# A gated delta rule without its state: products between two chunks, and a rearranged chain of decays

**Trace summary.** How to read it: one execution, slowest core, us unless ns; L and a number is a source line. 1 busy time by engine, 2 the same in 40 slices (tenths; PEclk the granted TensorE clock), 3 DMA queues, 4 the chain that set the end, 5 groups by cost and what they waited for, 6 DMA issues and landing times. The chain is left out here.

```text
span 2856.9 us, 80959 instructions
## 1 busy us (share of the span) xinstructions
PE 2723.1 (95%) x34198; PEld 1688.1 (59%) x34198; DVE 1829.7 (64%) x5116; ACT 1315.4 (46%) x3201; POOL 548.5 (19%) x690
## 2 busy tenths in 40 slices
PE   6999999999999999999999889999999999986998
PEld 3565655656555565555656556666666666653466
DVE  5565555556556555565656537888888988886533
ACT  3343343434334343343434226666766676774131
POOL 1222212122221222222122132132131221200020
PEclk9999999999999999999999889999999999998999
DMA  5010110110101101101101100000000000001341
GB/s 186 23 36 12 31 46 20 31 29 20 43 17 32 35 13 31 35 13 31 46 2 32 61 31 1 13 7 7 13 1 13 13 2 13 2 1 62 144 185 67
DMA packets 96777, 99.97 MB, mean 35 GB/s; under 512 B 38177, under 2 KB 84385, under 8 KB 95265
## 3 DMA queue, kind: packets, MB, share of 16 engines
q1 hardware_dynamic: 96256, 94.27, 10.3%
q0 software_dynamic: 160, 0.52, 0.0%
HBM read 89.93 MB, written 4.85 MB: 33 GB/s over the span
## 5 line engine op out<-in xcount | busy, mean ns | idle before, releaser
L202 PE MATMUL dr_p<-x_t,dr_w_g 128*128 128x512 f32 x1536 | 742.0, 610 | 11.0 <-DMA dr_w_g<-in_w_in 7.6
L1259 ACT ACTIVATE xa_probs<-xa_probs,xa_low 128x256 f32<-128x256 f32 x1024 | 430.2, 497 | 18.2 <-DVE xa_low L1426 13.8
L202 PEld LDWEIGHTS dr_p<-x_t,dr_w_g 128*128 128x128 f32 x1536 | 268.9, 191 | 227.8 <-issue 217.6
L1191 PEld LDWEIGHTS xa_t<-ident,xa_probs 128*128 128x128 f32 x2048 | 224.6, 141 | 159.3 <-ACT xa_probs L1259 97.8
L1191 PE MATMUL xa_t<-ident,xa_probs 128*128 128x128 f32 x2048 | 286.0, 280 | 21.8 <-ACT xa_probs_t L1265 15.3
L636 DVE SCALAR_TENSOR_TENSOR dr_acc<-dr_p,dr_taps,dr_acc 128x510 f32<-128x510 f32 (+2 forms) x384 | 285.2, 743 | 23.4 <-ACT dr_acc L494 15.5
L1426 DVE CUSTOM_DVE_ANT_0 xa_probs<-xa_s,xa_mask 128x256 f32<-128x256 f32 x512 | 209.6, 409 | 77.5 <-PE xa_s L1178 77.5
L1265 ACT ACTIVATE xa_probs_t<-xa_t 128x512 f32<-128x512 f32 x256 | 152.5, 596 | 230.2 <-PE xa_t L1191 230.2
L1426 DVE CUSTOM_DVE_ANT_0 xa_probs<-xa_s,xa_zeros 128x256 f32<-128x256 f32 x512 | 214.6, 419 | 0.0
L1435 DVE COPY xa_probs_t<-xa_t 128x512 f32<-128x512 f32 x256 | 176.4, 689 | 41.6 <-PE xa_t L1191 30.4
L854 POOL TENSOR_TENSOR dr_first<-dr_n_mat,dr_packed 32x256 f32<-32x256 f32 x128 | 92.1, 719 | 505.1 <-DVE dr_n_mat L762 499.5
(11 more groups left out here) (308 smaller groups left out, 4741.3 us busy)
## 6 DMA issues: line engine op xcount, KB each, us to landing
dr_alpha<-alpha_rows SPq DMA_DIRECT2D x64, 254.0 KB
dr_w_g<-in_w_in SPq DMA_DIRECT2D x48, 256.0 KB, 6.0
dr_alpha<-alpha_rows SPq DMA_DIRECT2D x32, 256.0 KB
ff_wide<-in_fw_qkv SPq DMA_DIRECT2D x8, 1024.0 KB, 15.3
x_t<-in_x_t SPq DMA_DIRECT2D x4, 1024.0 KB, 7.3
tokens<-in_x_tok SPq DMA_DIRECT2D x1, 4096.0 KB, 15.7
dr_wo_g<-in_w_out SPq DMA_DIRECT2D x8, 512.0 KB, 3.7
xa_ctx_b<-in_ctx_t SPq DMA_DIRECT2D x8, 512.0 KB, 3.9
```

Source lines behind the costliest of these rows:

```text
L202: mm = pe.matmul(bank[:, :], w_g[:, k, m, :], x_t[:, k, 2 * S * batch:2 * S * (batch + 1)], start=(k == 0), stop=(k == KC - 1))
L1191: mm = pe.transpose(bank_t[i % 2][:, at:at + P], probs[:, v % 3, i, kind, kt * P:(kt + 1) * P], ident)
L1259: op = act.activation(at, at, ACT.Exp, bias=low[:, v % 3, i, kind:kind + 1], scale=-1.0)
```

**Old kernel.**

| what | value |
|---|---|
| time, median of 3 runs (lowest to highest) | 2858.89 us (2856.67 to 2861.43) |
| time of the profiled execution / its span | 2858.66 us / 2856.9 us |
| TensorE busy over the span, granted clock | 2723.1 us (95%), 0.982 |
| VectorE, ScalarE, GpSimd busy over the span | 1829.7 (64%), 1315.4 (46%), 548.5 (19%) us |
| from the products within the chunks of one slot to the last output matmuls of that slot | 844.77 to 891.39 us |
| TensorE's idle time before g_step, 100 to 1690 us (all steps) | 23.4 us, 19.9 of it for VectorE's mask |
| TensorE's idle time before f_step, 100 to 1690 us (all steps) | 4.9 us, 3.8 of it for VectorE's x_started |
| GpSimd's kq_p, per operation (two in a slot) | 1183 ns |
| ScalarE's copies of k and of the state, per slot | 383 and 597 ns |
| start: polynomial of the decays with its mask, VectorE | 13 operations, 28.97 to 34.03 us |
| start: exp of the decays, ScalarE / first f_step, TensorE | 36.39 us / 58.90 us |

**Computes.**

```python
def gated_delta_rule(q, k, v, beta, alpha):       # 8 key heads, 16 value heads, 128 wide
    q = q * q.shape[-1] ** (-0.5)
    def step(Sm, inp):
        q_t, k_t, v_t, b_t, a_t = inp
        Sm = Sm * a_t[..., None, None]
        kv = jnp.einsum('bhk,bhkv->bhv', k_t, Sm)
        u = (v_t - kv) * b_t[..., None]
        Sm = Sm + k_t[..., None] * u[:, :, None, :]
        o = jnp.einsum('bhk,bhkv->bhv', q_t, Sm)
        return (Sm, o)
...
beta = jax.nn.sigmoid(x @ w_beta.T).transpose(0, 2, 1)
alpha = jnp.exp(-jnp.exp(log_A) * jax.nn.softplus(x @ w_alpha.T + dt_bias))
fused_qkv = silu(causal_conv4(x @ w_qkv.T))        # query and key l2-normalised
ctx = rms_norm(gated_delta_rule(query, key, value, beta, alpha))
return silu(x @ w_gate.T) * ctx @ w_out.T
```

**Patch.** Three parts:

1. The state is gone. TensorE multiplies k of chunk 0 with q and k of chunk 1 (`across`, two matmuls into the bank that held the turned k), the decay is multiplied onto these products, and kq_p is 128 x 128 per head between tokens of both chunks; `post_carry` and `post_o` multiply it with u0d, the updates of chunk 0 with their decay to the chunk's end. Turning k into token rows, its copy, the state's products and their copy go. `post_carry` takes the place in TensorE's queue where the state's products were.
2. The multiplies that make kq_p move from GpSimd to VectorE, between gamma_ends and the transpose that starts the solve, and read PSUM. The first f_step waits for them.
3. At the start the betas' sigmoid comes after the alphas' exp on ScalarE; the sums of the decays wait for the turned logits instead; a polynomial step is one operation (p + c) * u in place of two, and the mask comes ahead of the polynomial, without a wait behind it.

```diff
@@ -234,20 +232,24 @@
                 wait(pe, v_ready, 2 * (w + 1))
                 wait(pe, tok_copied, w)
                 wait(pe, y_added, 4 * (w - 1))
-                wait(pe, f64_taken, w)
                 for e in range(2):
                     for j in range(VH):
                         for c in range(NC):
                             at = (j * NC + c) * P
-                            pe.transpose(bank_n[e][:, at:at + P], v_t[:, j, e, c * P:(c + 1) * P], ident)
+                            mm = pe.transpose(bank_n[e][:, at:at + P], v_t[:, j, e, c * P:(c + 1) * P], ident)
+                mm.then_inc(turned, 1)
+
+            def across():
+                wait(pe, f64_taken, w)
                 for e in range(2):
-                    mm = pe.transpose(bank_f[:, e * P:(e + 1) * P], qk[:, par, 1, e, 0:P], ident)
-                mm.then_inc(turned, 1)
+                    mm = pe.matmul(bank_f[:, e * 2 * P:(e + 1) * 2 * P].rearrange("p (m n) -> p m n", m=2),
+                                   qk[:, par, 1, e, 0:P], qk[:, par, :, e, P:2 * P], start=True, stop=True)
+                mm.then_inc(across_done, 1)
 
             def f_step(s):
                 if s == 1:
                     wait(pe, x_started, w + 1)
-                    wait(pe, tok_copied, w + 1)
+                    wait(pe, kq_p_made, w + 1)
                 else:
                     wait(pe, yx_done, LOW * w + s - 1)
                 for n in range(EA):
...
@@ -316,24 +318,16 @@
                                        start=True, stop=True)
                 mm.then_inc(w0_done, 1)
 
-            def post_state():
+            def post_carry():
                 wait(pe, u0_made, w)
                 if solve:
                     wait(pe, qk_dec_made, w + 1)
                 else:
                     wait(pe, y_added, 4 * (w - 1))
                 for e in range(2):
-                    mm = pe.matmul(bank_m[0][:, e * VH * P:(e + 1) * VH * P], k_tok[:, oth, e, :],
-                                   u0d[:, e].rearrange("p j n -> p (j n)"), start=True, stop=True)
-                mm.then_inc(s_done, 1)
-
-            def post_carry():
-                wait(pe, s_copied, w)
-                wait(pe, kq_p_made, w)
-                for e in range(2):
                     for j in range(VH):
                         n = e * VH + j
-                        mm = pe.matmul(bank_m[1][:, n * P:(n + 1) * P], kq_p[:, oth, e, j, 1, :], state[:, e, j, :],
+                        mm = pe.matmul(bank_m[1][:, n * P:(n + 1) * P], kq_p[:, oth, e, j, 1, :], u0d[:, e, j, :],
                                        start=True, stop=True)
                 mm.then_inc(ks_done, 1)
 
...
-                        mm = pe.matmul(bank_n[e][:, at + P:at + 2 * P], kq_p[:, oth, e, j, 0, :], state[:, e, j, :],
+                        mm = pe.matmul(bank_n[e][:, at + P:at + 2 * P], kq_p[:, oth, e, j, 0, :], u0d[:, e, j, :],
...
@@ -417,6 +411,7 @@
                 return
             if solve:
                 products()
+                across()
                 turn_tokens()
             if post:
                 post_w0()
@@ -426,15 +421,13 @@
             if solve:
                 f_step(1)
             if post:
-                post_state()
-            if project:
-                proj(1, 1, 3)
+                post_carry()
+            if project:
+                proj(1, 1, 2)
             if solve:
                 g_step(1)
-            if post:
-                post_carry()
-            if project:
-                proj(1, 3, KC)
+            if project:
+                proj(1, 2, KC)
             if solve:
                 f_step(2)
             if post:
...
@@ -524,11 +517,6 @@
                 act.activation(qk_sq[:].rearrange("p m e n -> p (m e n)"), qk[:, oth].rearrange("p m e n -> p (m e n)"),
                                ACT.Square).then_inc(squared, 1)
                 act.wait_ge(gates_loaded, 32)
-                act.wait_ge(logits_turned, 1)
-                for j in range(VH):
-                    for c in range(NC):
-                        op = act.activation(unit_cols(beta_cols[:], c, j), logit_of(0, c, j), ACT.Sigmoid)
-                op.then_inc(beta_made, 1)
                 act.wait_ge(y_made, 1)
                 act.activation(u, w1, ACT.Exp, scale=-1.0).then_inc(exp_made, 1)
                 act.activation(neg_a[:], log_a[:], ACT.Exp).then_inc(expa_made, 1)
@@ -536,6 +524,10 @@
                 act.activation(small, u, ACT.Ln, bias=1.0).then_inc(ln_made, 1)
                 act.wait_ge(arg_made, 1)
                 act.activation(alpha_cols, log_alpha, ACT.Exp, scale=-1.0).then_inc(alpha_made, 1)
+                for j in range(VH):
+                    for c in range(NC):
+                        op = act.activation(unit_cols(beta_cols[:], c, j), logit_of(0, c, j), ACT.Sigmoid)
+                op.then_inc(beta_made, 1)
...
-                act.activation(k_tok[:, par].rearrange("p e n -> p (e n)"), bank_f[:, 0:2 * P], ACT.Copy)
...
@@ -566,9 +557,6 @@
                 op.then_inc(u0_made, 1)
             if project:
                 tap(0)
-            if post:
-                wait(act, s_done, w)
-                act.activation(state[:].rearrange("p e j n -> p (e j n)"), bank_m[0][:, :], ACT.Copy).then_inc(s_copied, 1)
...
+                if w < 0:
+                    v.wait_ge(beta_made, 1)
...
-                v.wait_ge(beta_made, 1)
+                v.wait_ge(logits_turned, 1)
...
-                then(v.tensor_scalar(poly, u, 1.0 / 7, -1.0 / 6, ALU.mult, ALU.add))
-                for c in (1.0 / 5, -1.0 / 4, 1.0 / 3, -1.0 / 2, 1.0):
-                    then(v.tensor_tensor(poly, poly, u, ALU.mult))
-                    then(v.tensor_scalar(poly, poly, c, None, ALU.add))
-                then(v.tensor_tensor(poly, poly, u, ALU.mult))
-                then(v.tensor_scalar(w1, u, 0.1, None, ALU.is_lt))
+                v.tensor_scalar(w1, u, 0.1, None, ALU.is_lt)
+                then(v.tensor_scalar(poly, u, 1.0 / 7, None, ALU.mult))
+                for c in (-1.0 / 6, 1.0 / 5, -1.0 / 4, 1.0 / 3, -1.0 / 2, 1.0):
+                    then(v.scalar_tensor_tensor(out=poly, in0=poly, scalar=c, in1=u, op0=ALU.add, op1=ALU.mult))
                 v.wait_ge(ln_made, 1)
                 then(v.tensor_tensor(poly, poly, small, ALU.subtract))
...
                 gamma_ends()
+                wait(v, across_done, w + 1)
+                for e in range(2):
+                    op = v.tensor_tensor(kq_p[:, par, e],
+                                         bank_f[:, e * 2 * P:(e + 1) * 2 * P].rearrange("p (m n) -> p m n", m=2)[:, None].to_broadcast([P, VH, 2, P]),
+                                         decays(e)[:, :, S + 1:SPAN][:, :, None, :].to_broadcast([P, VH, 2, P]), ALU.mult)
+                op.then_inc(kq_p_made, 1)
                 wait(v, y_started, w + 1)
                 v.transpose(yx[:, 1].rearrange("p n k -> p (n k)"), yx[:, 0].rearrange("p n k -> p (n k)")).then_inc(x_started, 1)
...
-                wait(g, qk_ready, 2 * (w + 1))
-                wait(g, decay_made, 2 * (w + 1))
-                for e in range(2):
-                    op = g.tensor_tensor(kq_p[:, par, e], qk[:, par, :, e, P:2 * P][:, None].to_broadcast([P, VH, 2, P]),
-                                         decays(e)[:, :, S + 1:SPAN][:, :, None, :].to_broadcast([P, VH, 2, P]), ALU.mult)
-                op.then_inc(kq_p_made, 1)
             if solve:
                 wait(g, yx_done, LOW * (w + 1))
-                wait(g, kq_p_made, w + 1)
```

More of the change, by code:

```diff
@@ L97, in delta_phase @@
         y_full = a.sb("y_full", [P, 2, 2 * VH * NC, P])
-        k_tok = a.sb("k_tok", [P, 2, 2, P])
         v_tok = a.sb("v_tok", [P, 2, 2, VH, NC, P])
@@ L107, in delta_phase @@
         u0d = a.sb("u0d", [P, 2, VH, P])
-        state = a.sb("state", [P, 2, VH, P])
         r1 = a.sb("r1", [P, 2, VH, P])
@@ L160, in delta_phase @@
         f64_done, f64_taken, g64_done, y64_made = sem("f64_done"), sem("f64_taken"), sem("g64_done"), sem("y64_made")
-        w0_done, u0_made, s_done, s_copied, ks_done, r1_made, w1_done, u1_made = (sem(n) for n in (
-            "w0_done", "u0_made", "s_done", "s_copied", "ks_done", "r1_made", "w1_done", "u1_made"))
+        w0_done, u0_made, across_done, ks_done, r1_made, w1_done, u1_made = (sem(n) for n in (
+            "w0_done", "u0_made", "across_done", "ks_done", "r1_made", "w1_done", "u1_made"))
         o_done, o_squared, den_made, rooted, inverted, o_normed = (sem(n) for n in (
```

**After the run.** The kernel needs nearly the same time, 0.41% less.

The changed kernel takes 2846.38 us (median of 5 runs, 2843.80 to 2848.59) against 2858.89 us (5 runs, 2856.67 to 2861.55): ratio 0.9959, 95% interval 0.9946 to 0.9972. It is 12.5 us faster. Its profiled execution took 2846.07 us.

The account below looks back on a forecast made before the run. The prediction took TensorE's queue to bound the kernel where the change acts; -10.5 us from 32 slots, -3.5 at the start and -1 in the last slot summed to -15 us, giving 2844 us, range 2836 to 2852.

Parts of the forecast that it names:

- TensorE's queue in the steady slots: Per slot: TensorE nearly gapless, other engines' work free if it fits their idle time; net -0.33 us, -10.5 us over 32 slots.
- two 128x128 transposes: Per slot on TensorE: the turning of k leaves the queue, worth about 0.22 us.
- The price of the state's products: Per slot on TensorE: the state's products leave the queue, worth 0.97 us from their start to the next step's.
- the products between the chunks: Per slot on TensorE: added, half as many matmuls as the products within the chunks, costing 0.86 us.
- The multiplies on VectorE: Ahead of the transpose releasing the first solve step: kq_p's multiplies fit VectorE's 2.37 us idle time and move nothing.
- The strongest contrary case: VectorE's multiplies or shorter solve cover stall TensorE 0.7 us per slot, +22 us, 2866 us; slower given 0.04.
- The start: Serial chain of the decays, up to the first solve step: shorter waits and polynomial together worth 3.5 us.
- The two steps of the forecast: At the start: sums no longer wait for the betas, about -1.9 us; polynomial with mask from 5.06 to about 3.4, -1.6 us.
- The last two slots: Slots' net -0.33 us each; the last also loses the state's copy and a handover, about 1 us by an estimate.

**Why the prediction came out right, and which of its sizes were off.**

Forecast were 2844 us, 15 us less, with 2836 to 2852; measured were 2846.4 us, 12.5 us less (ratio 0.9959, 0.9946 to 0.9972). The sum came nearer than its terms, and that is luck: the slots gave less than forecast, the last two of them more.

**The main cause is TensorE's queue in the steady slots.** It runs there almost without a gap (one wait of 0.62 us in a slot, before and after), so a slot shortens by what leaves the queue: two 128x128 transposes, 0.22 us. Undisturbed slots went from 50.05 to 49.83 us, over 30 slots 6.6 us, half of the 12.6 us between the two profiled executions; 1.2 us of it went back in slots in which TensorE stopped (told last), the start gave 3.4 us and the last two slots 3.75. With two such transposes put back, their result unused, the slot was 50.05 us again, though ScalarE's copies and GpSimd's multiplies stayed away. That the mechanism in the slots was TensorE's queue alone was forecast and held.

**The price of the state's products was off, and with it the slot: 0.33 us forecast, 0.22 measured.** The forecast took 0.97 us for them, from their start to the next step's start, and 0.86 us for the products between the chunks that replace them, two matmuls of the same shape. But the state's products stood directly behind products on 32x32 blocks, and 0.11 us of their row was the price of that place. The carry took the place and the price with it, and one piece of the projection now stands behind the other 32x32 products (four matmuls in 1.91 us instead of 1.81). With two unused matmuls of the state's shape put back at that place, their row showed 0.97 us, the carry fell from 0.99 to 0.89, and the slot rose by 0.86 us. So state out and products in cancel, and 0.11 us in each slot, 3.3 us in 30 slots, were counted that could not come. The Trainium skill, in TensorEngine Tiling (Array Packing), under Key Properties, says that changing the tiling mode drains TensorE. The trace is in line with that, with 0.11 us behind the change from 32x32 blocks to the whole array; that a drain is what takes them, no run here shows.

**The multiplies on VectorE were free, as forecast.** They filled 1.28 of the 2.37 us that VectorE had idled. Done twice in each slot, they left it at 49.83 us. The strongest contrary case, a stall of 0.7 us in each slot, did not come.

**The start was forecast at 3.5 us; from the logits' copy to the second slot it gave 3.40, but by another path.** The two steps of the forecast came: the sums of the decays, no longer waiting for the betas, began 1.58 us after the logits' copy instead of 3.57 (1.9 us less forecast), and the polynomial took 3.3 us instead of 5.06 (1.6 us less forecast). But the chain became only 2.4 us shorter: the last exp came 10.82 us after the logits' copy instead of 13.25. Missed was that the sigmoid ahead had let the exp's table load run during the sums: it stood at 26.63 us, with the sums ready at 28.49. In the changed program ScalarE has two waits ahead of that exp, and in its trace the load itself came only when the sums were ready, after 5.09 us of idle time that they ended. So 1.28 us of load came behind the sums. With one of the two waits moved ahead, the load ran 6 us earlier and the chain was shorter by another 1.3 us, 3.8 us in all. The Trainium skill, in ScalarE: Activation LUTs, under What ACT_TABLE_LOAD costs, gives about 1283 ns for a load and 1380 ns for a drain beside it. The trace agrees with the first; of the second it shows nothing here, for the exp began 0.02 us behind the load, and in the kernel before the load began 0.02 us behind the sigmoid.

Between the chain and the second slot lie stretches at the lower granted clock, which differ from one execution to the next. Before, the clock over the last two projections ahead of the first slot (the columns: stretch and its length in us; busy time and count of TensorE, weight loads, VectorE, ScalarE and GpSimd; granted clock; DMA share; GB/s):

```profile
42.00:50.40 8.40, 8.33 (x16) 3.77 (x17) 5.22 (x5) 2.39 (x4) 0.00 (x0) 0.82 0.86 336
```

And after, the same projections:

```profile
39.70:49.70 10.00, 9.95 (x16) 4.24 (x17) 5.65 (x5) 2.75 (x5) 1.68 (x2) 0.69 0.95 369
```

Counted from the logits' copy the matmuls began 2.7 us earlier. They took 10.1 us instead of 8.6, more of them at 1.2 GHz and fewer at 2.4, and 1.6 us were lost there. Ahead of the first solve step, where TensorE had idled 1.15 us, 0.6 us came back, and 1.6 us within the first slot, which did without a dip that it had before (four projection matmuls in 3.61 us at a granted clock of 0.52, after in 1.98 at 1.00). The dip is no property of the kernel before: with the transposes put back, and with the multiplies done twice, it was there in the changed kernel, and the projections ahead took 8.7 us. In sum these losses differed less. In all five executions with the new start and the load where the change puts it, one of them without the rest of the change, the second slot came 64.6 to 65.0 us after the copy; with the old start it came 68.3 us after it, and 66.6 us in the changed kernel with the old start, which had little of either loss. So the new start is worth 1.6 to 3.7 us in the traces. The timed runs do not separate such sizes: with the new start alone the ratio was 0.9995 (0.9986 to 1.0005).

**The last two slots were forecast too small: 1.7 us (1 us for the state's copy and its handover, and twice 0.33) against 3.75 measured.** They have no projections to fill waits: TensorE was busy 56.4 of their 74.1 us before, where it is busy 49.4 of 50.05 us in a steady slot, and the granted clock was 0.75 instead of 1.00. At 1.2 GHz a step takes up to twice as long there (four output matmuls 3.78 us, the next four 1.98). In the last slot the state's step was serial. Before:

```profile
1645.17 1.42 PE L326 MATMUL dr_m<-dr_u0d,dr_k_tok 128*128 128x256 f32 x4 [2.26 <-ACT dr_u L565]
1647.27 2.07 PE L336 MATMUL dr_m<-dr_state,dr_kq_p 128*128 128x128 f32 x8 [0.69 <-ACT dr_state L571]
```

After, where the carry follows u0 at once:

```profile
1636.13 1.80 PE L330 MATMUL dr_m<-dr_u0d,dr_kq_p 128*128 128x128 f32 x8 [2.27 <-ACT dr_u L556]
1638.71 2.08 PE L339 MATMUL dr_m<-dr_r,dr_y_full 128*128 128x128 f32 x8 [0.78 <-DVE dr_r L772]
```

From the state's start to the carry's start 2.10 us were gone at one blow, 1.4 of them matmuls and 0.7 the wait for the copy. The forecast had 1 us for the copy and 0.33 for the matmuls, their price less that of the products between the chunks; but the last slot solves nothing and has no such products, and the state's matmuls took 1.42 us there. Another 1.0 us came behind the carry and 0.6 us in the slot before, and such amounts differ from one execution to the next: the two slots took 68.3 to 70.9 us in five executions without the state's products, and 74.0 and 74.1 us in the two with them. With the unused matmuls put back and no copy they took 73.0 us.

**Not forecast at all:** in each of the two profiled executions three slots are longer by 0.9 to 3.5 us, where TensorE stops for 0.6 to 1.5 us inside a run of equal matmuls. They cost 5.9 us before and 7.1 after. That is 1.2 us against the change in these two executions, and no property of it: in five other executions with the changed slots, two of them with unused matmuls put back, such slots cost 1.0 to 5.6 us. What stops TensorE there stays open.

**What to carry to other kernels.**

The time from one step's start to the next belongs partly to the place: a full-array product that stands first behind products on small blocks took 0.11 us more here, and whatever takes its place pays it next. Price a removed step by the same shape in the middle of a run of its kind, and count the changes from small blocks to the full array before and after. And when an activation is moved away from in front of another, look where the next table load goes: it needs a place before its data are ready, and in this program a second wait ahead of the activation took that place away, 1.3 us of the chain.

**What the runs showed of the hardware.**

The first products on the whole array behind 32x32 products took 0.11 us more than the same products elsewhere (0.97 against 0.86 us, 1.91 against 1.81). Equal executions of the start differ by 1.7 us in a single run of products: the logits' took 3.64 us at a granted clock of 1.00 or 5.34 us at 0.68, which is about half of what the new start won. A table load of ScalarE takes 1.28 us, and with two waits ahead of its activation it ran behind the data, with one of them moved away 6 us ahead of the activation.
